# Fetching the split expert weights after the stores of the normalised rows, in the second expert stage of a macaron layer

## The chip, the cores and the metric

The kernel runs on one core of a Trainium2 chip. The metric is the device time of one execution in microseconds (us); lower is better. An execution is also recorded by the hardware profiler, and the rows below are from that record.

## The reference

The input is `x`, 2 x 1024 tokens of 512 features in float32. The layer is a sandwich:

```
x = x + 0.5 * moe(layernorm(x))
x = x + ssm(layernorm(x))
x = x + 0.5 * moe(layernorm(x))
```

`moe` is a mixture of 8 experts with 2 chosen for each token, and both `moe` calls use the same weights:

```
logits = einsum('td,ed->te', xf, gate_w)          # 2048 x 8
top_w, top_i = top_k(logits, 2); top_w = softmax(top_w)
gates[t, top_i] = top_w
y = einsum('td,edo->eto', xf, expert_w) + expert_b # expert_w: 8 x 512 x 512
out = einsum('te,eto->to', gates, y)
```

`ssm` is a state-space block (projection, convolution, scan, gated norm, projection). It matters here only as what fills the long middle of the run.

## The kernel before, in words

The program has three blocks that run one after another: the first expert stage (`mixes[0]`), the state-space block, and the second expert stage (`mixes[1]`). The change is in the third. Both expert stages use the same functions, with a different `m`.

**Split weights.** Products are made in a reduced-precision form of float32, so each weight is held in two parts, high and low. The first stage loads the weights, splits them, and then stores both parts to DRAM (`keep_experts`, L393). The second stage does not split again: `fetch_expert` (L389) reads the two parts of one expert back, 1024 KB each. That makes 16 transfers, 16.78 MB, issued by POOL. They fill `m.w`, which nothing but the expert products read.

**Normalised rows.** The 2048 tokens are 16 tiles of 128, in 4 blocks (`NQ`) of 4 tiles (`QT`). VectorE (DVE) takes the statistics of block q+1, then writes the normalised rows of block q (`norm_apply`, L351). POOL makes the reciprocal root for each block (`norm_rstd`, L362). The buffer of normalised rows holds two blocks. So the rows of block 2 (L359) wait until block 0 has been stored to `xn_rows` in DRAM and its tiles have been transposed, and block 3 waits in the same way for block 1. SP issues the four stores (L406, 1024 KB each) and behind them the load of the expert biases `mix_eb` (L413, 2048 KB).

**Routing.** TensorE (PE) transposes each tile (L378) and multiplies it by the gate (L439). DVE picks the two best experts (L600 to L612), and from the counts it makes slot numbers (L621 to L636). Then DVE waits for all stores of `xn_rows` (L639) before L640, which starts the making of the table of slots (L640 to L666). There are 39 slot tiles of 128 slots.

**Products.** For each slot tile POOL gathers 128 rows of `xn_rows` by the table (L561, an indirect DMA). PE transposes them (L474), ScalarE and DVE split them in two parts (L536, L686), and PE makes 12 matmuls with the weights of the tile's expert (L483). The result goes out through DVE (L695) and a scatter by POOL (L555). PE waits ahead of its loop, once, for all 16 fetched weight parts, behind the transposition of the first slot tile:

```
turn_slots(0, 0)
...
for n in range(NE // 2):
    pe.wait_ge(w_back[n], 64)
```

At the end each token's two results are read back and added (`combine`, L712), and the output is stored.

**What POOL does in order in `mix_pool`.** Before the change: root of block 0, the four transfers of experts 0 and 1, root of block 1, the next four, and so on; then the wait for all stores of `xn_rows` (`m.norm.stored`, two semaphores); then gathers and scatters. Transfers that POOL issues, direct and indirect, run in one software queue (q0 on the page), and those of SP in another (q1).

Of the kernel before, what the change touches and what calls it, by code (L numbers as in the profile page):

```python
# [38 lines left out]
NE = 8  # L39
# [68 lines left out]
def build(nc, hidden, w_in, b_in, conv_w, conv_b, a_log, d_param, dt_bias, norm_w, w_out, b_out,  # L108
          mup, gate_w, expert_w, expert_b, out):
    ctx = ExitStack()  # L110
    with ctx:
# [197 lines left out]
        mixes = [Mix("mix1", 0), Mix("mix2", 1)]  # L309
# [52 lines left out]
        def norm_rstd(pool, nm, q):  # L362
            pool.wait_ge(nm.var_ready, nm.at(NQ, q + 1))
            nc.gpsimd.tensor_tensor(rstd[:, q * QT:(q + 1) * QT], var_eps[:, q * QT:(q + 1) * QT], minus_half[:, 0:QT], ALU.pow
                                    ).then_inc(nm.rstd_ready, 1)
# [23 lines left out]
        def fetch_expert(pool, m, e):  # L389
            for p in range(2):  # L390
                pool.dma_start(m.w[p][:, e * KD * D:(e + 1) * KD * D], w_parts[p][e * P:(e + 1) * P, :]).then_inc(w_back[e // 2], 16)
# [151 lines left out]
        def mix_pool(pool, m):  # L543
            if m is mixes[1]:
                pool.wait_ge(w_kept, 32 * NE)
            for q in range(NQ):
                norm_rstd(pool, m.norm, q)
                if m is mixes[1]:
                    fetch_expert(pool, m, 2 * q)
                    fetch_expert(pool, m, 2 * q + 1)  # L550
            for h in range(2):
                pool.wait_ge(m.norm.stored[h], m.at(8 * NQ, 8 * NQ))
            def scatter(n):
                pool.wait_ge(m.y_ready, m.at(SLOT_STEPS, U + n + 1))
                nc.gpsimd.indirect_dma_start(pair_rows[:, :], bass.IndirectOffsetOnAxis(m.place[:, n:n + 1], 0), m.y_sb[:, n % U, :], None  # L555
                                             ).then_inc(m.y_out[n % U], 16)

            pool.wait_ge(m.table_ready, m.at(2, 1))
            for n in range(MAX_SLOT_TILES):
                pool.wait_ge(m.turned, m.at(SLOT_STEPS, n + 1))  # L560
                nc.gpsimd.indirect_dma_start(m.xg[:, n % U, :], None, xn_rows[:, :],  # L561
                                             bass.IndirectOffsetOnAxis(m.table[:, n:n + 1], 0)).then_inc(m.xg_in[n % U], 16)
                if n == U:
                    pool.wait_ge(m.table_ready, m.at(2, 2))
                if n >= U + 2:
                    scatter(n - U - 2)
            for n in range(MAX_SLOT_TILES - U - 2, MAX_SLOT_TILES):
                scatter(n)
# [159 lines left out]
        m = mixes[0]  # L728
# [35 lines left out]
        @block1.gpsimd  # L764
        def _(pool):
            nc.gpsimd.memset(ones[:], 1.0).then_inc(s_pool, 1)
            pool.wait_ge(s_pool, 1)

            def mask(dst, src, op, row, col):
                nc.gpsimd.affine_select(out=dst[:], in_=src[:], pattern=[[col, P]], compare_op=op, fill=0.0, base=0,  # L770
                                        channel_multiplier=row).then_inc(s_pool, 1)

            mask(ident, ones, ALU.is_equal, 1, -1)
            mask(le, ones, ALU.is_ge, -1, 1)
            nc.gpsimd.iota(iota_e[:], pattern=[[1, NE]], base=0, channel_multiplier=0, allow_small_or_imprecise_dtypes=True
                           ).then_inc(s_pool, 1)
            nc.gpsimd.iota(tile_start[:], pattern=[[P, MAX_SLOT_TILES]], base=0, channel_multiplier=0,
                           allow_small_or_imprecise_dtypes=True).then_inc(s_pool, 1)
            nc.gpsimd.memset(minus_half[:], -0.5).then_inc(s_pool, 1)
            nc.gpsimd.iota(iota_p[:], pattern=[[1, P]], base=0, channel_multiplier=0, allow_small_or_imprecise_dtypes=True  # L780
                           ).then_inc(s_pool, 1)
            nc.gpsimd.iota(token_id[:], pattern=[[P, NT]], base=-TOKENS, channel_multiplier=1, allow_small_or_imprecise_dtypes=True
                           ).then_inc(s_pool, 1)
            nc.gpsimd.iota(spare_row[:], pattern=[[P, MAX_SLOT_TILES]], base=TOKENS, channel_multiplier=1, allow_small_or_imprecise_dtypes=True
                           ).then_inc(s_pool, 1)
            pool.wait_ge(s_pool, 9)
            pool.sem_inc(masks_made, 1)
            mix_pool(pool, mixes[0])
# [1056 lines left out]
        @block3.gpsimd  # L1845
        def _(pool):
            mix_pool(pool, mixes[1])
# [38 lines left out]
```

## Time and profile before

| | us |
|---|---|
| median of 3 runs | 1502.71 (1501.9 to 1503.38) |
| the profiled execution, its own time | 1499.3 |
| its span in the trace | 1497.6 |
| PE busy | 1242.7 (83%) |
| DVE busy | 1043.4 (70%) |
| POOL busy | 383.3 (26%) |
| first expert stage, about | 0 to 245 |
| state-space block, about | 245 to 1254 |
| second expert stage, about | 1254 to 1497 |
| its router part (the change is in it) | 1254 to 1332 |
| its products, PE busy all through | 1332 to 1456 |

Times in rows are us from the start of the span. The page says that the core's 16 DMA engines moved 209.42 MB. A row of the timeline has start, duration, engine, line, operation, what is written and read, and how often; in brackets how long the engine had been idle and what ended it. Rows of the chain of work that ended last give a start, a duration and what the time went to.

### The profile page before, as it was taken

The page shows a single profiled execution, that of the slowest core. Times are in us where ns is not written, and L with a number is a line of the kernel's source. Part 1 is how long each engine was busy: PE and PEld are TensorE (multiplying, and loading weights), DVE is VectorE, ACT ScalarE, POOL GpSimd, SP SyncE. Part 2 cuts the span into 40 slices and gives each one's busy share as a digit, 9 for nine tenths or more (in the row PEclk, how much of TensorE's full clock was granted, in tenths as well). Part 3 has the DMA queues.
Part 4 walks back from the last instruction along what each step waited for, and adds up shares of the span by engine and source line. Part 5 has one row for each costly group of instructions (what it writes and reads, how often), then busy time and mean ns, then how long its engine had stood idle before and what let it go on. Part 6 is the DMA issues. An engine that isn't in the chain of part 4 may idle for free. (4 is left out here: it accounts for less than half of the span.)

```text
span 1497.6 us, 26304 instructions
## 1 busy us (share of the span) xinstructions
PE 1242.7 (83%) x7619; PEld 968.8 (65%) x7620; DVE 1043.4 (70%) x1648; ACT 525.9 (35%) x1200; POOL 383.3 (26%) x443
## 2 busy tenths in 40 slices
PE   6668990686789999989899999999999986769990
PEld 6546880565567767767677677677677655748870
DVE  6643336988478878879788688788788775344435
ACT  2411110367345444434444344444444330201110
POOL 1044650610112112121122212122121213036640
PEclk9999995798899999999999999999999995569995
DMA  9479446135723233323323232232333203944449
GB/s 362 155 313 359 162 140 238 37 113 169 207 81 107 77 95 92 82 79 97 91 72 109 73 88 92 73 101 80 93 94 88 66 8 129 411 155 163 161 139 343
DMA packets 111969, 209.42 MB, mean 140 GB/s; under 512 B 13711, under 2 KB 40955, under 8 KB 107543
## 3 DMA queue, kind: packets, MB, share of 16 engines
q1 hardware_dynamic: 96832, 150.86, 31.6%
q0 software_dynamic: 14784, 57.68, 10.9%
q8 instruction: 22, 0.36, 0.1%
q14 instruction: 53, 0.43, 0.1%
q10 hardware_dynamic: 278, 0.10, 0.0%
HBM read 145.67 MB, written 62.91 MB: 139 GB/s over the span
## 5 line engine op out<-in xcount | busy, mean ns | idle before, releaser
L1217 ACT ACTIVATE x_tok<-bank,dt_tok 128x64 f32<-128x64 f32 x512 | 119.1, 315 | 466.9 <-PE bank L1043 466.9
L1032 PE MATMUL bank<-xn_hi,w_hi 128*128 128x512 f32 x512 | 216.1, 422 | 12.8 <-DVE w_lo L1261 12.8
L1094 PE MATMUL bank<-wo_hi,y_both 128*128 128x512 f32 x512 | 203.9, 440 | 2.5 <-DVE xres L1338 2.5
L1032 PE MATMUL bank<-xn_hi,w_lo 128*128 128x512 f32 x512 | 202.5, 396 | 0.0
L1032 PE MATMUL bank<-xn_lo,w_hi 128*128 128x512 f32 x512 | 202.3, 395 | 0.0
L1387 POOL TENSOR_TENSOR b_dec<-b_tok,wts 128x128 f32<-128x128 f32 x128 | 57.0, 445 | 487.6 <-DVE wts L1301 487.6
L695 DVE TENSOR_TENSOR mix_y_sb<-bank,mix_eb 128x512 f32<-128x512 f32 x78 | 54.0, 692 | 167.6 <-issue 89.6
L1301 DVE TENSOR_TENSOR_SCAN wts<-a_flat,ident 128x512 f32<-128x512 f32 x128 | 155.6, 1216 | 10.8 <-issue 10.8
L1338 DVE SCALAR_TENSOR_TENSOR xres<-bank,rs_grp,xres 128x512 f32<-128x512 f32 x128 | 95.8, 748 | 82.6 <-PE bank L1094 72.7
L1279 DVE SCALAR_TENSOR_TENSOR x_c<-x_raw,par,x_c 128x512 f32<-128x512 f32 x192 | 145.6, 759 | 11.0 <-DVE x_c L1279 4.3
L483 PE MATMUL bank<-mix_w_hi,mix_xg_T_hi 128*128 x312 | 130.9, 419 | 10.9 <-issue 10.9
L536 ACT CAST mix_xg_T_hi<-bank 128x512 fp32r<-128x512 f32 x78 | 45.7, 586 | 258.0 <-PE bank L474 258.0
L1311 DVE TENSOR_TENSOR wts<-wts,g_in 128x512 f32<-128x512 f32 x128 | 130.8, 1022 | 3.8 <-POOL b_dec L1387 2.6
L1032 PEld LDWEIGHTS bank<-xn_hi,w_hi 128*128 128x128 f32 x512 | 97.4, 190 | 41.6 <-DVE w_lo L1261 13.2
L483 PE MATMUL bank<-mix_w_hi,mix_xg_T_lo 128*128 x312 | 123.7, 397 | 0.0
L483 PE MATMUL bank<-mix_w_lo,mix_xg_T_hi 128*128 x312 | 123.2, 395 | 0.0
L561 POOL DMA_INDIRECT mix_xg<-xn_rows,mix_table x78 | 78.1, 1001 | 175.2 <-DVE mix_place L666 96.6
L1094 PEld LDWEIGHTS bank<-wo_hi,y_both 128*128 128x128 f32 x512 | 102.8, 201 | 24.0 <-DVE xres L1338 4.7
L1032 PEld LDWEIGHTS bank<-xn_hi,w_lo 128*128 128x128 f32 x512 | 97.3, 190 | 21.7
L1032 PEld LDWEIGHTS bank<-xn_lo,w_hi 128*128 128x128 f32 x512 | 97.8, 191 | 16.9
L1094 PE MATMUL bank<-wo_lo,y_both 128*128 128x512 f32 x256 | 106.0, 414 | 0.0
L555 POOL DMA_INDIRECT pair_rows<-mix_y_sb,mix_place x78 | 77.4, 993 | 57.9 <-DVE mix_y_sb L695 49.7
(239 smaller groups left out, 2281.5 us busy)
## 6 DMA issues: line engine op xcount, KB each, us to landing
a_flat<-a_rows SPq DMA_DIRECT2D x128, 256.0 KB, 3.4
mix_w_raw<-pair_rows SPq DMA_DIRECT2D x16, 1024.0 KB, 12.8
w_raw<-in_L_attn_W_in_dram SPq DMA_DIRECT2D x36, 256.0 KB, 3.0
mix_w_raw<-in_L_ffn_expert_w_dram SPq DMA_DIRECT2D x8, 1024.0 KB, 11.6
xn_rows<-mix_xn SPq DMA_DIRECT2D x8, 1024.0 KB, 13.9
w_parts_hi<-mix_w_hi SPq DMA_DIRECT2D x8, 1024.0 KB, 19.6
w_parts_lo<-mix_w_lo SPq DMA_DIRECT2D x8, 1024.0 KB, 22.0
g_rows<-g_stage SPq DMA_DIRECT2D x16, 512.0 KB, 2.8
```

Of the source, the lines that this page charges most:

```text
L483: last = nc.tensor.matmul(out_banks[u][:], m.xg_T[px][:, u, k, :], m.w[pw][:, ds(e * KD + k * D, D)], start=(k == 0 and n == 0), stop=(k = ...
L555: nc.gpsimd.indirect_dma_start(pair_rows[:, :], bass.IndirectOffsetOnAxis(m.place[:, n:n + 1], 0), m.y_sb[:, n % U, :], None).then_inc(m.y ...
L561: nc.gpsimd.indirect_dma_start(m.xg[:, n % U, :], None, xn_rows[:, :], bass.IndirectOffsetOnAxis(m.table[:, n:n + 1], 0)).then_inc(m.xg_in ...
L695: nc.vector.tensor_tensor(m.y_sb[:, u, :], out_banks[u][:], m.eb[:, ds(e, D)], ALU.add).then_inc(m.y_ready, 1)
L1032: last = nc.tensor.matmul(banks[i % 2][:], w_grp[pw][:, i, k, :], xn[px][:, k, b.tb * BLK:(b.tb + 1) * BLK], start=(k == 0 and n == 0), st ...
L1094: last = nc.tensor.matmul(banks[7][:], y_part[py][:, j, i * P:(i + 1) * P], wo[pw][:, j, :], start=(j == 0 and n == 0), stop=(j == CT - 1 ...
L1217: last = nc.scalar.activation(x_tok[:, c % 2, h * HD:(h + 1) * HD], banks[2 + c % 2][:, h * HD:(h + 1) * HD], ACT.Copy, scale=dt_tok[:, ds ...
L1279: ins = nc.vector.scalar_tensor_tensor(dst, src[:, k:k + BLK], w[k], dst, ALU.mult, ALU.add)
L1301: nc.vector.tensor_tensor_scan(wts[:, c, :], a_rep[:, c, :], ident4[:], 0.0, ALU.mult, ALU.add).then_inc(scan_done, 1)
L1311: nc.vector.tensor_tensor(w, w, g_in[:, b.par, c * P:(c + 1) * P][:, None, :].to_broadcast([P, GH, P]), ALU.mult).then_inc(wts_ready, 1)
L1338: nc.vector.scalar_tensor_tensor(row, banks[7][:], rs_grp[:, b.par, i:i + 1], row, ALU.mult, ALU.add).then_inc(out_added, 1)
L1387: nc.gpsimd.tensor_tensor(b_dec[:, c % 2, :].rearrange("p (h n) -> p h n", h=GH), b_tok[:, b.par, c * NS:(c + 1) * NS][:, None, :].to_broa ...
```

## The change

`mix_pool` no longer issues the fetches between the roots of the blocks. It issues all 16 behind the wait for the stores of `xn_rows`:

```diff
             for q in range(NQ):
                 norm_rstd(pool, m.norm, q)
-                if m is mixes[1]:
-                    fetch_expert(pool, m, 2 * q)
-                    fetch_expert(pool, m, 2 * q + 1)
             for h in range(2):
                 pool.wait_ge(m.norm.stored[h], m.at(8 * NQ, 8 * NQ))
+            if m is mixes[1]:
+                for e in range(NE):
+                    fetch_expert(pool, m, e)
             def scatter(n):
```

The number of transfers, their sizes and their order among themselves are as before. The first expert stage is untouched.

## Rows read from the trace of the kernel before

**Rows 1.** Chain that ended last, second expert stage: start, us, what.

```profile
1267.55 24.70 DMA xn_rows<-mix_xn
...
1294.32 19.61 DMA xn_rows<-mix_xn
...
1325.99 3.50 DMA mix_xg<-xn_rows,mix_table
...
1331.67 4.95 PE bank L483 x12
```

**Rows 2.** Timeline of PE, second stage: start, us, engine, line, operation, [idle before].

```profile
1261.41 1.94 PE L378 MATMUL bank<-ident,mix_xn 128*128 128x128 f32 x8 [7.99 <-DVE mix_xn L359]
...
1328.04 1.12 PE L474 MATMUL bank<-ident,mix_xg 128*128 128x128 f32 x4 [5.10 <-DMA mix_xg<-xn_rows,mix_table]
1329.62 1.11 PE L474 MATMUL bank<-ident,mix_xg 128*128 128x128 f32 x4 [0.46 <-DMA mix_xg<-xn_rows,mix_table]
```

**Rows 3.** Timeline of DVE, second stage: last logits, last slot numbers, start of the table.

```profile
1304.70 0.19 DVE L600 COPY mix_logits<-bank 128x32 f32<-128x32 f32 x1 [4.55 <-PE bank L439]
...
1310.37 0.17 DVE L636 TENSOR_SCALAR mix_slot_part_i<-mix_slot_i 128x32 uint32<-128x32 uint32 x1
1314.05 0.20 DVE L640 CAST mix_slot_part<-mix_slot_part_i 128x64 f16<-128x64 uint32 x1 [3.50 <-DMA xn_rows<-mix_xn]
```

**Rows 4.** Timeline of PE and DVE, the same steps in the first stage.

```profile
14.85 1.94 PE L378 MATMUL bank<-ident,mix_xn 128*128 128x128 f32 x8 [8.12 <-DVE mix_xn L359]
```

```profile
31.74 0.55 DVE L359 TENSOR_SCALAR mix_xn<-xres,mean,rstd 128x512 f32<-128x512 f32 x1 [1.69 <-PE bank L378]
...
54.71 0.18 DVE L600 COPY mix_logits<-bank 128x32 f32<-128x32 f32 x1
...
60.59 0.20 DVE L640 CAST mix_slot_part<-mix_slot_part_i 128x64 f16<-128x64 uint32 x1
```

**Rows 5.** Timeline of SP and of POOL, second stage: what each issues.

```profile
1262.66 32.02 SPq L406 DMA_DIRECT2D xn_rows<-mix_xn  x4
1294.72 0.51 SPq L413 DMA_DIRECT2D mix_eb<-in_L_ffn_expert_b_dram  x1
```

```profile
1258.87 0.67 POOL L391 DMA_DIRECT2D mix_w_hi<-w_parts_hi  x1
...
1273.32 0.56 POOL L391 DMA_DIRECT2D mix_w_lo<-w_parts_lo  x1
1324.63 1.06 POOL L561 DMA_INDIRECT mix_xg<-xn_rows,mix_table  x1 [50.75 <-DVE mix_place L666]
```

**Rows 6.** DMA issues, second stage: last number is us from issue to landing.

```profile
xn_rows<-mix_xn SPq DMA_DIRECT2D x1, 1024.0 KB, 19.6
```

```profile
mix_eb<-in_L_ffn_expert_b_dram SPq DMA_DIRECT2D x1, 2048.0 KB, 24.0
```

```profile
mix_w_hi<-w_parts_hi POOLq DMA_DIRECT2D x1, 1024.0 KB, 5.3
```

```profile
mix_w_lo<-w_parts_lo POOLq DMA_DIRECT2D x1, 1024.0 KB, 40.1
```

**Rows 7.** DMA issues at 16 and at 58.5 us, and one kind of the page.

```profile
xn_rows<-mix_xn SPq DMA_DIRECT2D x1, 1024.0 KB, 7.2
```

```profile
mix_eb<-in_L_ffn_expert_b_dram SPq DMA_DIRECT2D x1, 2048.0 KB, 7.1
```

```profile
g_rows<-g_stage SPq DMA_DIRECT2D x16, 512.0 KB, 2.8
```

**Rows 8.** Busy time by stretch; last numbers: PE clock, DMA share, GB/s.

```profile
1261.00:1264.00 3.00, 2.59 (x12) 2.40 (x13) 3.00 (x7) 1.17 (x2) 2.98 (x5) 0.50 1.03 399
```

```profile
1268.00:1280.00 12.00, 11.77 (x59) 11.68 (x57) 2.94 (x11) 2.93 (x5) 4.45 (x8) 0.50 1.06 409
```

```profile
28.00:44.00 16.00, 16.00 (x80) 16.00 (x80) 9.40 (x41) 6.62 (x12) 0.00 (x0) 1.00 1.05 393
```

**Rows 9.** DMA queues of the whole span: packets, MB, share of 16 engines.

```profile
q0 software_dynamic: 14784, 57.68, 10.9%
```

## The prediction, on record before the change was run

> **What bounds the kernel now.** I read the slices of the page first: in the stretch before the last products the PE is slow and DMA is full. Then I read the chain of waits there [rows 1]. Of the 77.1 us from the block's start at 1254.6 to the first expert product at 1331.67, the chain gives 24.70 and 19.61 us to two stores of normalised rows. So the change aims at something real: stores of 1 MB that crawl beside the fetch. The last store took 19.6 us [rows 6], one of half the size elsewhere 2.8 [rows 7]. Next I read what the crawl costs, which is much less than 44 us, since PE works meanwhile. PE starts its 16 tiles at 1261.41 [rows 2], and DVE takes the last logits at 1304.70 [rows 3], 43.29 us later. In the first stage, where no store is so late, the same steps run from 14.85 to 54.71 [rows 4], 39.86 us. PE has the same 1.94 us for its first group in both [rows 2, 4], though the granted clock is 0.50 (1.2 GHz) here and 1.00 (2.4 GHz) there [rows 8]; so the pace of the first stage can be carried over. The crawl costs 43.29 - 39.86 = 3.4 us here, and then 3.5 us more ahead of L640 [rows 3]. It costs about 6.9 us in all up to the table.
>
> The other resource is the DMA itself. At 1.03 to 1.06 of its share it moves 399 to 409 GB/s [rows 8]. The stretch has to move 16.78 MB of weights, 4.19 MB of rows and 2.10 MB of biases. Before, the weights had a long lead: the last fetch, issued at 1273.32 [rows 5], landed 40.1 us later [rows 6], at 1313.4, and PE wanted the weights at about 1331. They are 18 us early. The change spends that slack: the question is whether more than 18 us.
>
> **Part 1, the stores are freed.** The stats and the first two blocks of rows don't change. The third block no longer waits for store 0. The last rows of the fourth then wait for PE, as in the first stage: they end at 31.74 + 0.55 - 14.85 = 17.44 us after PE's start [rows 4], here at 1278.9. The last store is issued at once. Its landing time with an idle DMA is not in the trace at this size. Nearest are 2.8 us for 512 KB and 7.1 us for 2048 KB [rows 7]; on the line between them 1024 KB gives 4.2. The low end is 2.8, the high end the 7.2 us that the same store took in the first stage among loads of weights [rows 7]. I take 4.2: landed at 1283.1. The table begins at 1261.41 + (60.59 - 14.85) = 1307.15 instead of 1314.05 [rows 2 to 4]. The first gather, at 1324.63 before [rows 5], is issued at 1317.7.
>
> **Part 2, the fetch is late.** POOL passes its wait at 1283.2 instead of issuing from 1258.87, 24.4 us later. Behind the wait on POOL stand only the fetches and the gathers; the gathers are wanted at 1317.7 at the earliest, and 16 issues of about 0.6 us each [rows 5] end at about 1293, so the issuing is covered. The roots now have no fetch ahead of them on POOL, worth nothing, as DVE works on the next statistics then.
>
> When does the last of the 16 land? The first fetch landed 5.3 us after its issue [rows 6] although three more were issued behind it, so a queue's transfers are served in turn. The other 15 take 15 x 1.0486 MB at the measured rate. Mixed with the stores it was 409 GB/s, with fetches alone 399 over a short stretch that still has the ramp in it [rows 8]. I take 411: 38.3 us. The biases share the DMA: their load, issued at 1279.3, has to follow the last store. Before, it landed at 1318.7 and the store ahead of it at 1313.9 [rows 5, 6], 4.8 us for it. Now it would end at about 1287.6, and the fetch's data flow from about 2 us after its issue, 1285.3; some 2.3 us of it fall on the fetch. Last landing: 1283.3 + 5.3 + 38.3 + 2.3 = 1329.2. That is 15.8 us later than before. A check by bytes: 19.93 MB (store 3, biases, weights) from about 1280 at 409 GB/s are 48.7 us, 1328.7, and about 1 us to landing.
>
> **Part 3, what is late next.** The weights land 2 us before the old start of the products, so it looks as if they just fit. But PE transposes slot tiles ahead of the products, and these need gathers. Gathers and fetches are in the same queue: q0's 57.68 MB [rows 9] are 16.78 of weights and 156 gathers and scatters of 0.262 MB (40.9). So the first gather, issued at 1317.7, sits behind 11 us of weights, and lands a quarter of a fetch, 0.65 us, after the last: 1329.85. Before, PE took up the first gather at 1328.04 [rows 2] and the products began 3.63 us later [rows 1]. Of these 0.46 us were a wait for gather 1 [rows 2], which is now right behind in the queue; the steps through ScalarE and DVE fill nearly all of it, so I keep 3.63. Products start at 1333.5, against 1331.67: **+1.8 us**. From there PE was busy all through, and nothing in the loop changes, so the shift stays to the end. The profiled execution would take 1499.3 + 1.8 = 1501.1. The median shown is 3.4 us above the profiled one; the same step on it gives **1504.5 us**. How fast PE comes back from 1.2 to 2.4 GHz in its first products may shift this by about 0.6 us either way, which is an estimate.
>
> The Trainium skill has two rules that would move the sum. "DMA: Bandwidth & Descriptors", section "Anatomy of one DMA — SWDGE (gpsimd) path", prices a transfer at 2.0 us plus its bytes at 436 GB/s; the stretches with fetches here show 399 and 409 [rows 8], but what that rate would bring is a rival below. The same page's "Specifications" put a core's HBM limit at about 358 GB/s. By that the weights would take some 6 us longer, and the end would come at about +8; the 399 GB/s of a stretch with fetches alone [rows 8] speak against it.
>
> **The rivals.**
> *B, gathers pass the fetches.* If the queue served the gathers beside the fetches, PE would have its first slot tile by 1322 and wait for weights alone: 1329.2, then one transposition (1.11) and 0.9 us up to the first product, about 1331.3. That is -0.4, 1502.3. For it: nothing in the trace shows a gather behind fetches. Against it: one queue, and the first fetch was not slowed by those behind it.
> *C, a faster pipe.* Freed of the small-packet stores the fetch might run at the 437 GB/s that the biases had (2.10 MB in 4.8 us). Then its 15 transfers take 36.0 instead of 38.3 us: -0.5 against before, 1502.2. The rate of the page cited above, 436, is the same within 1%. Against it: the 399 in the stretch with fetches alone.
> *D, the other side: faster.* The table sets the end, not the weights. This is so if the last fetch lands before the first gather would land anyway, 1317.7 + 3.4 = 1321.1. Then all of the 6.9 us is won: 1495.8. It needs the 16 fetches in 37.8 us, the latency and the biases in it; beside those 7.6 us some 30 stay for 15.7 MB, 520 GB/s, and no row is above 437. A gain over 3 us already needs the weights 4.8 us sooner than I have them, 470 GB/s. Or stores that land so quickly, and biases so light, that the fetch starts several us sooner; but the last rows wait for PE until 1278.9.
> *E, slower by more.* The fetch starts later and runs at a lower rate. With 7.2 us for the store (+3.0, of which the biases, done by then, give back 2.3) and 393 GB/s, the rate of pure loads in the first stage [rows 8] (+1.7), the products start at +4.2; gathers that take their whole idle latency of 3.4 us behind the last fetch instead of 0.65 add 2.7: +6.9 at most. For it: the store crawled whenever something else ran, and pure loads were at 393. Against it: at 1278.9 the DMA has nothing to do.
>
> **How the numbers follow.** The measurement tells a change from none at about 0.2%, 3.0 us. Forecast A (+1.8, give or take 1.5) has 0.48, B 0.12, C 0.10, D 0.06, E 0.24. Past +3.0 lie all but a little of E and a fifth of A: slower 0.32. Faster is D and a trace of C: 0.07. Within 0.2%: 0.61. The range reaches from -2.2 (C and B together, with an early store) to +6.5 (nearly the upper end of E): 1500.5 to 1509.2.
>
> **What would show it.** Right: no wait of L359 on stores, L640 near 1307 without a wait, last store landed near 1283, fetches from 1283 on, a DMA full from 1283 to 1329, the first gather 12 us from issue to landing, PE idle from about 1316 to 1330, and the chain going through a weight or gather transfer. B shows in a first gather of 3 to 9 us while fetches still run, C in 430 GB/s or more, D in a PE that waits for the table, E in a last fetch past 1332 or a long gap between the last fetch and the first gather. Wrong would be a products' start before 1328 or after 1339, or a change in the pace of the products (124 us of PE work).

## The result, and the profile after

The changed kernel takes 1506.42 us (median of 19 runs) against 1501.9 us for the kernel before, timed beside it. The ratio is 1.0027, with a 95% interval of 1.0014 to 1.0039, so it is slower by 2.1 to 5.9 us. The forecast was slower by 1.8 us, called more likely "within 0.2%" than "slower". The time lies in the stated range and the sign was right; the size was too small.

One profiled execution of each kernel can be compared only from the start of the block that was changed. The state-space block ahead of it is the same code and varies from one execution to the next: over the eleven profiles of this case the block starts between 1254.6 and 1264.3 us. Up to the first product things repeat closely within the block: in the seven profiles in which no store holds it up, L640 comes 52.44 to 52.47 us after the start. From the first product to the end the eleven profiles have 165.2 to 166.7 us, so a whole block is good to about 0.7 us; that before has 165.93 and after 165.94 is closer than the spread. So below, **in-block** time means us from the first instruction of the second expert stage (1254.57 before, 1260.00 after). Whole block: 243.03 before, 246.00 after. That is **+3.0 us**, inside the timed interval.

The chain of waits of the changed kernel in this block (start, us, what it went to):

```profile
1303.33 3.23 PE bank L439 x16
1306.58 0.20 DVE mix_logits L600
...
1312.46 0.20 DVE mix_slot_part L640
...
1321.95 0.19 DVE mix_table L663
1322.15 0.27 issue
1322.42 14.07 DMA mix_xg<-xn_rows,mix_table
1336.49 0.04 issue
1336.54 1.98 PE bank L474 x8
```

Both pieces of `xn_rows` of [rows 1] are gone: the chain now runs through the PE's own tiles. In their place one gather takes 14.07 us where it took 3.50. DVE's timeline shows the same:

```profile
1275.94 2.37 DVE L359 TENSOR_SCALAR mix_xn<-xres,mean,rstd 128x512 f32<-128x512 f32 x5
1278.84 0.55 DVE L359 TENSOR_SCALAR mix_xn<-xres,mean,rstd 128x512 f32<-128x512 f32 x1 [0.53 <-PE bank L378]
...
1283.74 0.55 DVE L359 TENSOR_SCALAR mix_xn<-xres,mean,rstd 128x512 f32<-128x512 f32 x1 [1.91 <-PE bank L378]
...
1312.25 0.17 DVE L636 TENSOR_SCALAR mix_slot_part_i<-mix_slot_i 128x32 uint32<-128x32 uint32 x1
1312.46 0.20 DVE L640 CAST mix_slot_part<-mix_slot_part_i 128x64 f16<-128x64 uint32 x1
```

No row of L359 waits for a store, only for PE's transpositions (L378), and L640 follows L636 without the 3.50 us of [rows 3]. In-block L640 is at 52.46 against 59.48: the 7.0 us forecast for the table are there.

What ate them is on POOL and PE (timelines), and in the landings of the transfers (last number, us from issue):

```profile
1290.45 0.67 POOL L391 DMA_DIRECT2D mix_w_hi<-w_parts_hi  x1 [13.02 <-DMA xn_rows<-mix_xn]
...
1298.54 0.54 POOL L391 DMA_DIRECT2D mix_w_lo<-w_parts_lo  x1
1322.42 1.05 POOL L561 DMA_INDIRECT mix_xg<-xn_rows,mix_table  x1 [23.34 <-DVE mix_table L663]
```

```profile
1316.90 4.45 PE L464 MATMUL bank<-mix_hot_high,mix_hot_low 128*128 128x39 f16 x32 [7.34 <-DVE mix_hot_low L650]
1336.54 1.97 PE L474 MATMUL bank<-ident,mix_xg 128*128 128x128 f32 x8 [15.19 <-DMA mix_xg<-xn_rows,mix_table]
1340.06 0.79 PE L483 MATMUL bank<-mix_w_hi,mix_xg_T_hi 128*128 x1 [1.56 <-DVE mix_xg_T_lo L686]
```

```profile
xn_rows<-mix_xn SPq DMA_DIRECT2D x1, 1024.0 KB, 4.3
xn_rows<-mix_xn SPq DMA_DIRECT2D x1, 1024.0 KB, 5.6
mix_eb<-in_L_ffn_expert_b_dram SPq DMA_DIRECT2D x1, 2048.0 KB, 11.4
mix_w_hi<-w_parts_hi POOLq DMA_DIRECT2D x1, 1024.0 KB, 7.9
...
mix_w_lo<-w_parts_lo POOLq DMA_DIRECT2D x1, 1024.0 KB, 37.3
mix_xg<-xn_rows,mix_table POOLq DMA_INDIRECT x1, 14.1
```

The first store takes 4.3 us instead of about 17, the last 5.6 instead of 19.6 [rows 6]. The last fetch, issued at 1298.54, lands at 1335.8, in-block 75.8, against 58.9 before. The first gather lands at 1336.5, 0.65 us behind it, and PE, idle for 15.19 us, starts at once. The DMA is full in the whole stretch that decides (busy time by stretch; the last number is GB/s, ahead of it DMA share and PE clock):

```profile
1294.00:1334.00 40.00, 17.16 (x96) 15.81 (x96) 17.55 (x70) 3.99 (x7) 8.06 (x13) 0.50 1.09 420
```

### The profile page after: what moved, and what is told of

It reads as the page before. It is cut to its first block and busy times, and to the rows that moved or that the text cites. A ratio compares the mean times of both kernels' runs of the same rounds, so it can differ in the third digit from the quotient of the medians.

```text
span 1506.0 us, 26304 instructions
## 1 busy us (share of the span) xinstructions
PE 1248.6 (83%) x7619; PEld 973.2 (65%) x7620; DVE 1045.0 (69%) x1648; ACT 525.7 (35%) x1200; POOL 383.0 (25%) x443
## 5 line engine op out<-in xcount | busy, mean ns | idle before, releaser
L1094 PEld LDWEIGHTS bank<-wo_hi,y_both 128*128 128x128 f32 x512 | 103.4, 202 | 24.1 <-DVE xres L1338 4.7
```

The lines of the kernel that those rows point to most:

```text
L1094: last = nc.tensor.matmul(banks[7][:], y_part[py][:, j, i * P:(i + 1) * P], wo[pw][:, j, :], start=(j == 0 and n == 0), stop=(j == CT - 1 ...
```

## The experiments

The theory after the result: behind the last store the block is bound by bytes in the DMA. The last store, the biases and 16.8 MB of weights stand in front of the first gather, and each of their bytes moves the products. Rivals: the loss is the place of the gathers in POOL's queue; or it has nothing to do with the pipe, and the table or POOL's issuing sets the end. The first seven kernels were profiled once each, for their in-block times. The mark of the result is the in-block time of the first product: 77.10 before, 80.06 after.

### Biases ahead of the stores

```diff
 def mix_sync(sp, m, last):
     nm = m.norm
+    if m is mixes[1]:
+        sp.dma_start(m.eb[:], ...).then_inc(bias_in, 16)
     ...
-    sp.dma_start(m.eb[:], ...).then_inc(bias_in, 16)
+    if m is mixes[0]:
+        sp.dma_start(m.eb[:], ...).then_inc(bias_in, 16)
```

> The changed kernel, with the 2048 KB load of the expert biases issued ahead of the stores of the normalised rows in the second stage, where the DMA has nothing to do, instead of right behind the last store. Times from the start of that block; the products start at 77.1 before and at 80.1 in the changed kernel. Theory (the DMA pipe behind the last store sets the end, and the biases are 5 us of it): the last store lands in 4.3 us like the other three instead of 5.6, the first fetch in 5.3 instead of 7.9, the last fetch at 71.7 instead of 75.8, products at 75.9, 4.1 us sooner than in the changed kernel. Rival 1 (the biases cost only the 2.3 us of my sum, and the last store is slow for another reason): products at 77.8. Rival 2 (something besides DMA bytes sets the end): no change, 80.1.

Measured: products at 77.46, 2.6 us sooner than in the changed kernel. Last store and first fetch in its trace:

```profile
xn_rows<-mix_xn SPq DMA_DIRECT2D x1, 1024.0 KB, 4.3
...
mix_w_hi<-w_parts_hi POOLq DMA_DIRECT2D x1, 1024.0 KB, 5.2
...
mix_w_lo<-w_parts_lo POOLq DMA_DIRECT2D x1, 1024.0 KB, 35.9
```

The slow last store (5.6 to 4.3) and the slow first fetch (7.9 to 5.2) were both the biases. The first fetch lands 3.9 us sooner, but the last only 2.6, at 73.2: the first rival's price of 2.3 was nearer than the theory's 4.1. I had the parts right and their sum wrong. Once data of the fetches flow, the DMA is as fast in both: 413 GB/s from 1292.5 to 1300 in the changed kernel, 411 in the like stretch here, 1290.5 to 1298. The difference lies in the 2.5 us before, from POOL's first issue to the first data (busy time by stretch, in the changed kernel and then here):

```profile
1290.00:1292.50 2.50, 2.50 (x14) 2.50 (x15) 0.00 (x0) 0.59 (x1) 2.05 (x4) 0.50 1.02 426
```

```profile
1288.00:1290.50 2.50, 2.50 (x14) 2.50 (x14) 0.99 (x9) 0.63 (x2) 1.99 (x4) 0.50 0.30 49
```

In the changed kernel the biases fill it, here it is nearly empty. So of the biases' 5 us (2.10 MB at 420 GB/s) about 2 had used a time in which the DMA would have been idle anyway. By this change alone the kernel only draws level: products at 77.46, against 77.10 before.

### Four more transfers in front

```diff
+    def fetch_spare(pool, m, n):
+        for e in range(n):
+            pool.dma_start(spare_rows[...], w_parts[0][...]).then_inc(spare_in, 16)
     ...
     if m is mixes[1]:
+        fetch_spare(pool, m, 4)
         for e in range(NE):
             fetch_expert(pool, m, e)
```

SP waits for `spare_in` where it already waits for the last scatters, far behind.

> The changed kernel with four more transfers of 1024 KB (from DRAM to a spare place in DRAM) issued by POOL ahead of the 16 fetches. Theory (bytes in front of the first gather set the end, one for one): 4.19 MB at 420 GB/s, products 10.0 us later than the 80.1 of the changed kernel, 90.1; if a copy within DRAM is slower than a load, as much later as the first fetch lands later, and the first gather still lands 0.65 us behind the last fetch. Rival (the table or the issue by POOL sets the end and the DMA has slack): less than that, 80.1 to 85.

Measured: products at 91.87, 11.8 us later than in the changed kernel, 2.8 us for each of the 4.19 MB. Nothing absorbed any of it:

```profile
1344.01 1.97 PE L482 MATMUL bank<-ident,mix_xg 128*128 128x128 f32 x8 [26.98 <-DMA mix_xg<-xn_rows,mix_table]
1347.54 0.79 PE L491 MATMUL bank<-mix_w_hi,mix_xg_T_hi 128*128 x1 [1.55 <-DVE mix_xg_T_lo L695]
```

PE's wait for the first gather grew from 15.19 to 26.98 us, and the table stayed at its in-block 62. The first fetch lands 18.1 us after its issue at in-block 32.15, so at 50.3 instead of 38.4: the whole delay arose in the four copies, which took 3.0 us each where a fetch takes 2.5. That gives about the 1.8 us over the expected 10. The rival with slack in the DMA is out.

### The fetch in SP's queue

```diff
+    else:                      # mix_sync, second stage, behind the biases
+        for h in range(2):
+            sp.wait_ge(nm.stored[h], nm.at(8 * NQ, 8 * NQ))
+        for e in range(NE):
+            for p in range(2):
+                sp.dma_start(m.w[p][...].bitcast(F32), w_parts[p][...]).then_inc(w_back[e // 2], 16)
```

and none of it in `mix_pool`. The wait for the first stage's stores of the weights (`w_kept`) moves from POOL to the start of SP's part.

> The changed kernel with the same 16 fetches, in the same place behind all stores, issued by SP into its queue instead of by POOL. The gathers then have POOL's queue to themselves. Theory (gathers stand in line behind the fetches): the first gather now lands 8 to 9 us after its issue, as gathers did beside the stores of the first stage, instead of 14.1, so while fetches still run; the last fetch lands 1 to 2 us later for the gathers' bytes; PE transposes the first slot tile long before, and products start about 2.2 us behind the last fetch instead of 4.3: 77.5 to 79 instead of 80.1. Rival (the gathers are slow because the DMA is full, not because of the line): the first gather still takes 12 us or more, products at 80 or later.

Measured: the gathers no longer stand in line, and it gains nothing: products at 79.87 against 80.06.

```profile
mix_xg<-xn_rows,mix_table POOLq DMA_INDIRECT x1, 7.8
...
mix_w_lo<-w_parts_lo SPq DMA_DIRECT2D x1, 1024.0 KB, 29.0
```

```profile
1327.98 1.11 PE L482 MATMUL bank<-ident,mix_xg 128*128 128x128 f32 x4 [9.61 <-DMA mix_xg<-xn_rows,mix_table]
1335.82 1.11 PE L482 MATMUL bank<-ident,mix_xg 128*128 128x128 f32 x4 [6.72 <-DMA mix_w_lo<-w_parts_lo]
```

The first gather lands in 7.8 us, as the theory said, so it was the line that held it for 14. PE takes it at 1327.98 and then waits 6.72 us more, now for the last weights. These land at in-block 78.4 instead of 75.8. The three gathers, 0.79 MB, now go ahead of the last weights, and with them most of a fourth, issued at 72.4 and landed at 78.6: 1.9 to 2.5 us of bytes at 420 GB/s. The mix is also slower (377 GB/s in the last 16 us); how the 2.6 us divide between the two is not shown. The line in POOL's queue is real, but it only decides who comes last in a full pipe. The expected 77.5 to 79 allowed 1 to 2 us for that and was short by about 1.

### Part of the fetch early

All of these have the fetch in two parts. With two experts early:

```diff
     for q in range(NQ):
         norm_rstd(pool, m.norm, q)
+        if m is mixes[1]:
+            for e in {0: (0, 1)}.get(q, ()):
+                fetch_expert(pool, m, e)
     for h in range(2):
         pool.wait_ge(m.norm.stored[h], ...)
     if m is mixes[1]:
-        for e in range(NE):
+        for e in range(2, NE):
             fetch_expert(pool, m, e)
```

> The fetch in two parts: experts 0 and 1 (4 transfers) behind the root of block 0 as in the kernel before, experts 2 to 7 (12 transfers) behind all stores as in the changed one. Theory (both kernels lose to one queue each: before, the stores to the fetch, after, the gathers to the fetch): the early 4.2 MB use a DMA that is idle until store 1 and delay store 0 to about 18 us, which costs PE nothing; the table is as early as in the changed kernel (L640 at 52.5), the last fetch lands at 65.8, the first gather at 66.5, products at 70.1: 7.0 us sooner than before, 10 sooner than in the changed kernel. Rival (any fetch beside stores makes the whole chain of stores late): L640 at 55 to 59 and products at 74 to 77.

With four early, `{0: (0, 1), 1: (2, 3)}` and `range(4, NE)`:

> The fetch in two parts as in the run with two experts early, now with experts 0 to 3 (8 transfers) early, behind the roots of blocks 0 and 1, and 4 to 7 behind all stores. Times from the block's start. Theory: the early part holds the DMA to about 30 us, so store 0 lands at 25 as before (PE stalls 0.4), store 1 at about 33 instead of 37.8 (no second stall), the last store at about 41, L640 at 52.9; only 8 transfers are behind it, so the weights are there before the gathers: the first gather has no line before it, lands 3.5 us after its issue at 62.8, and the table sets the end: products at 70.0 (71.4 with two experts early, 77.1 before). Rival (the late part still sets the end, as the biases and the last store are late): first gather 5 us or more, products at 71 or later.

With two early and the biases ahead of the stores, as above:

> Two experts early and also the load of the biases ahead of the stores. Theory (with two early, 1.9 us of line are left in front of the first gather; the biases first take 2.6 us off the last fetch as they did alone): the gathers' own latency sets the end, first gather landed 3.4 us after its issue at 62.4, products at 69.5. Rival (the biases now hold up store 0 and with it PE or the early fetches): L359 of block 2 after 25, L640 later than 52.5, products at 71 or later.

With six early, `{0: (0, 1), 1: (2, 3), 2: (4, 5)}` and `range(6, NE)`:

> Six experts early (12 transfers, behind the roots of blocks 0, 1 and 2), two behind all stores. Theory (stores crawl as long as early fetches are in the DMA, here to about 45 us): the rows of blocks 2 and 3 wait as before (L359 at 25.0 and 37.8), PE loses 3.2 us again, but the last store is free from 45 on and lands before 50, so L640 has no wait: 56.0; first gather issued at 65.9, products at 73.1, 4.0 sooner than before. Rival (only the last store matters, not where the early fetches end): L640 at 52.5 to 53 and products at 70.

Measured, in-block us:

| experts early | rows of blocks 2, 3 (L359) | L640 | first gather lands in | first product | block |
|---|---|---|---|---|---|
| all (before) | 25.0, 37.8 | 59.5 | 3.4 | 77.1 | 243.0 |
| six | 24.5, 37.3 | 55.5 | 3.4 | 72.5 | 239.2 |
| four | 24.6, 33.9 | 52.6 | 4.6 | 70.9 | 236.5 |
| two | 20.8, 23.3 | 52.5 | 5.4 | 71.4 | 237.2 |
| two, biases first | 21.6, 24.1 | 52.5 | 3.5 | 69.6 | 235.7 |
| none (the change) | 15.9, 18.8 | 52.5 | 14.1 | 80.1 | 246.0 |

(Before, PE's first transposition, at in-block 73.47, came 3.4 us after the gather's issue.) The table shows both sides of the trade. From none to two early the last fetch comes sooner at no price: the early 4.2 MB run where the DMA had little to do, and though the rows of block 2 now wait 4.75 us for store 0, they stay ahead of PE, as L640 at 52.5 shows. With six early the stall before block 3 is back, as DVE's timeline shows:

```profile
1280.86 1.91 DVE L359 TENSOR_SCALAR mix_xn<-xres,mean,rstd 128x512 f32<-128x512 f32 x4 [8.47 <-DMA xn_rows<-mix_xn]
1293.65 1.92 DVE L359 TENSOR_SCALAR mix_xn<-xres,mean,rstd 128x512 f32<-128x512 f32 x4 [10.88 <-DMA xn_rows<-mix_xn]
```

It costs the 3 us by which L640 is later, but the last store is free. Only with the biases first or six early does the gather land in its own 3.4 to 3.5 us, so that the table sets the end. Timelines of PE with two early, then with the biases first too:

```profile
1328.08 1.97 PE L474 MATMUL bank<-ident,mix_xg 128*128 128x128 f32 x8 [6.53 <-DMA mix_xg<-xn_rows,mix_table]
```

```profile
1321.64 1.12 PE L477 MATMUL bank<-ident,mix_xg 128*128 128x128 f32 x4 [4.57 <-DMA mix_xg<-xn_rows,mix_table]
1323.08 1.11 PE L477 MATMUL bank<-ident,mix_xg 128*128 128x128 f32 x4 [0.32 <-DMA mix_xg<-xn_rows,mix_table]
1325.32 0.79 PE L486 MATMUL bank<-mix_w_hi,mix_xg_T_hi 128*128 x1 [1.13 <-issue]
```

The misses: two early came 1.3 us later than the 70.1 expected, as the last store was again slowed by the biases behind it, and the late fetches began at 31.3, later still than the 30.45 of the changed kernel. Four early was to be bound by the table and was not quite: the gather still stood in line for 1 to 2 us, and products were 0.9 late. Two early with the biases first met its 69.5, six early beat its 73.1 by 0.6.

### Timed

> The version with two experts early and the biases first, timed against the kernel before. In its profile the block of the second stage was 235.7 us long against 243.0 before, and what lies ahead of that block is the same code. Theory (only the router part of this block changed): the ratio of the medians is 1 - 7.3 / 1502, 0.995, with an interval below 1. Rival (fetches and stores placed otherwise cost time elsewhere in the program, which one profile hides): 0.997 or more.

Two early and biases first: 1493.8 us (median of 12) against 1502.7 for the kernel before (median of 23), ratio 0.9956, interval 0.9940 to 0.9972. By the ratio that is 6.6 us less (4.2 to 9.0), where the block had 7.3. It beats the kernel before, and with it the changed one, which was slower still.

> The version with four experts early, timed against the kernel before. Its block was 236.5 us long in the profile, 6.6 less than before, though that execution as a whole had a long start of the block and took 1502.4 us. Theory (the spread between executions comes from the state-space block ahead, which is the same code): ratio 0.9957. Rival (the long start belongs to this version): ratio 1.0 or near it.

Four early: 1498.95 us, ratio 0.9972, interval 0.9958 to 0.9986, which is 4.2 us less (2.1 to 6.3). The block had 6.6 less, just past the upper end. A second profile of it has a block of 238.3 instead of 236.5, 4.7 less than before. Of the 1.8 us between the two, 0.8 lie ahead of the first product, with the first gather landing in 5.5 us instead of 4.6, and 1.0 behind it. The version with biases first had 235.7 both times. Two profiles each are too few to say that one version varies more than the other. The long start of the block in its first profile did not belong to the version.

## Why the prediction was right or wrong

**Range and sign were right, the chances leaned wrong.** 0.61 went to "within 0.2%" and 0.32 to slower; the measured +0.27% is slower, by an interval that reaches down to 0.14%. The mechanism was the one named, and the runs bear it out: the 7 us won at the table are lost, because the fetch is then late and the first gather sits behind it.

In-block, the terms of the sum:

| term | predicted | measured |
|---|---|---|
| last rows written, last store issued | 24.3 | 24.3 |
| an undisturbed store of 1024 KB | 4.2 us | 4.3 us |
| the last store | 4.2 us | 5.6 us |
| first fetch issued | 28.7 | 30.45 |
| first fetch lands, biases included | 7.6 us | 7.9 us |
| the other 15 | 38.3 us | 37.5 us |
| last fetch landed | 74.6 | 75.8 |
| gather behind it | 0.65 us | 0.65 us |
| from there to the first product | 3.63 us | 3.52 us |
| table begins, L640 | 52.6 | 52.46 |
| first product | 78.9 | 80.06 |

**The term that was mis-sized is the last store.** The prediction took 4.2 us for it "with an idle DMA", yet had the biases issued 0.4 us behind it, and let them wait for the store's end: "their load ... has to follow the last store". That was read off the kernel before, where the biases landed 4.8 us after the store. They do not wait. The store took 5.6 us here, 5.2 in the runs with four more transfers and with the fetch in SP's queue, where the biases are also behind it, and 4.3 in the run with the biases first. 5.6 against the sum's 4.2 is 1.4 us. Between the store's landing and POOL's first issue the sum had 0.2 us, and 0.55 passed. Together these are the 1.7 us by which the fetch began late. The first fetch took 0.3 more than predicted. The rate then gave 0.8 back, 420 GB/s once only fetches run and not the 411 taken, and the way to the product 0.1. The sum came out 1.1 us short in the block; that it was not 2.0 short is luck, as the faster fetch was held for a rival and not for the sum.

**Rival B was mispriced.** It said that gathers passing the fetches would bring -0.4 us against before. The run with the fetch in SP's queue made the gathers pass, and products came at +2.8 against before. The last weights landed 3.8 us behind B's 74.6: 1.2 as in the changed kernel, and 2.6 more with gathers ahead of them, whose bytes B's sum left out.

**Rival C was half right.** The stretch of fetches ran at 420 GB/s, above the 399 and 409 of [rows 8], below 437. The Trainium skill's page "DMA: Bandwidth & Descriptors", section "Anatomy of one DMA — SWDGE (gpsimd) path", has 2.0 us and 436 GB/s for a transfer that GpSimd issues. As an estimate from it, one of 1.05 MB takes 4.4 us; no such transfer runs alone here, and the nearest, the undisturbed store that SP issues, took 4.3. The page's "Specifications" limit of about 358 GB/s for a core's HBM traffic does not hold this kernel back, which has one core at work: the 40 us at 420 GB/s are nearly all reads of DRAM, and the measurement decides.

**Rival D** is what the version with two experts early and biases first reaches by other means: there the table sets the end and 7.3 us are won, close to the 6.9 worked out. **Rival E** was right in its first part, a later start of the fetch, by 1.7 of its 3.0 us; its low rate and its late gathers did not come.

The pace of the products did not change, and PE came back to its higher clock in its first 12 matmuls as before: they take 0.63 us each at first and 0.39 to 0.40 from the eleventh (before) or twelfth (after) on. The granted clock is 0.98 over the next 125 us in both, with PE busy for 124.9 of them or more.

What stays open: the ratio puts the difference at 4.1 us (2.1 to 5.9), the block accounts for 3.0. The rest is within the interval, and with a spread of 10 us in the start of the block between executions no run here could assign it.

## What to carry to other kernels

A transfer moved to a later point frees what it crowded and crowds what comes next, so add up all bytes between its new issue and the first use of anything behind it, and compare that with the slack that it had. When both extremes lose, split: send as much early as fits in the time in which the DMA is empty and no one needs the stores yet, the rest late. And look at who else is queued at the moment of the hand-over: here a 2 MB load of biases that nobody wanted for 40 us was worth 2.6 us.

## What the runs showed of the hardware

A store issued by SP beside a backlog of POOL's fetches gets only a fraction of the DMA: 17 to 25 us for 1 MB where 4.3 are needed alone, with the DMA at 409 GB/s all the time. From 1262 to 1313 in the kernel before, SP's queue moved 4.58 MB in 2125 packets and POOL's 16.31 MB in 2246, so a packet of the stores is much smaller than one of the fetches; whether that is the reason is not shown, as no run changed it. Two transfers issued by SP half a microsecond apart overlap: a 1024 KB store took 5.2 to 5.6 us with a 2048 KB load right behind it in the same queue, 4.3 without. And SP itself waits when it has about ten transfers outstanding. In the run with the fetch in its queue, nine of the first ten issues took 0.33 to 1.02 us and the fifth 1.52; the eleventh, at 1292.98, when not even the first had landed (at 1295.4), took 2.15, and those behind it 2.1 to 3.5. POOL issued all 16 at about 0.54 us each.
